# DLRM tower: the gather leaves its own tile by DMA, the stacked high parts go to PSUM, and the rotations are fetched at the start of a turn

### What does this kernel compute?

```python
e = jnp.stack([tbl_0[ids[:, 0]], ..., tbl_38[ids[:, 38]]], axis=1)   # 1024 x 39 x 16
x0, xk = e, e
for idx, (W, b) in enumerate(((w0, b0), (w1, b1), (w2, b2))):        # 128 outputs each
    z = jnp.einsum('bhd,bkd,hks->bsd', x0, xk, W) + b[None, :, None]
    z = jax.nn.relu(z)
    if idx != 2:
        xk = z[:, :64, :]
        direct.append(z[:, 64:, :])
    else:
        direct.append(z)
z = jnp.sum(jnp.concatenate(direct, axis=1), axis=-1)                # 1024 x 256
h = jnp.concatenate([z, dense_ctx], axis=1)
h = jnp.maximum(h @ W_top1 + b_top1, 0.0)                            # 512
h = jnp.maximum(h @ W_top2 + b_top2, 0.0)                            # 256
y = h @ W_top3
```

### Which lines change?

The gathered tile is laid out over 128 partitions with 10 rows of a table each, where it was 117 partitions with 11, and it is double-buffered (`even` and `odd`). SyncE's DMAs write it to DRAM straight from `gathered`; ScalarE's copy to `leaving` is gone. GpSimd's gathers are spread otherwise over the turn (7, 2 and 1 of them). The stacked high part is made by two copies of 64 partitions, the one for the low part's operand into PSUM (bank 7, in the last turn bank 0), and VectorE subtracts that PSUM copy. SyncE issues the write of tile t+2 and the load of its rotations at the beginning of turn t, once unit 0b is formed, and then the five slices of `x0_spread` in the order b, a, c, d, e; before, the rotations came last.

```diff
@@ -22,8 +22,9 @@
 GROUPS = P // FIELDS
 GP = GROUPS * FIELDS
-SLOTS = -(-SAMPLES // GROUPS)
-LAST_SLOTS = SAMPLES - (GROUPS - 1) * SLOTS
+SLOTS = -(-FIELDS * SAMPLES // P)
+FULL = FIELDS * SAMPLES // SLOTS
 ROTATIONS = FIELDS // 2 + 1
 C0 = -(-ROTATIONS // GROUPS)
@@ -104,6 +105,7 @@
 H2 = 256
 CTX = 16
 TOP_LOADS = 11
+WRITES = 3
 M1 = H1 // P
 M2 = H2 // P
 BANK = 512
@@ -124,11 +126,10 @@
         x0_dram = nc.dram_tensor("x0_rows", [1 + TILES * 2 * FIELDS, TILE], F32, kind="Internal").ap()
-        ids_sb = sb("ids_sb", [GP, TILES * SLOTS], I32)
-        offsets_sb = sb("offsets_sb", [GP, SLOTS], I32)
-        rows_sb = sb("rows_sb", [GP, SLOTS], I32)
-        gathered = sb("gathered", [GP, SLOTS * DIM])
-        leaving = sb("leaving", [GP, SLOTS * DIM])
+        ids_sb = sb("ids_sb", [P, TILES * SLOTS], I32)
+        offsets_sb = sb("offsets_sb", [P, SLOTS], I32)
+        rows_sb = sb("rows_sb", [P, 2, SLOTS], I32)
+        gathered = sb("gathered", [P, 2, SLOTS * DIM])
         x0_rep = sb("x0_rep", [GP, TILE])
         prod = sb("prod", [P, RING, UNIT, TILE])
         own_hi = sb("own_hi", [P, UNIT, TILE], F32R)
@@ -203,6 +204,9 @@
         ps0, ps1, ps2 = (ps[:, i, :] for i in range(3))
+        stacked_ps, stacked_ps_end = ps[HALF:P, 7, :], ps[HALF:P, 0, :]
         rep_ps = ps[0:GP, 3, :]
         x1 = ps[:, 4, :]
         x2 = ps[:, 5, :]
@@ -214,11 +218,11 @@
         ids_loaded = sem("ids_loaded")
         rows_ready = sem("rows_ready")
         rows_seen = sem("rows_seen")
-        tile_gathered = sem("tile_gathered")
-        leaving_ready = sem("leaving_ready")
-        x0_written = sem("x0_written")
+        tile_gathered = [sem("tile_gathered_" + half) for half in ("even", "odd")]
+        x0_written = [sem("x0_written_" + half) for half in ("even", "odd")]
         rep_loaded = sem("rep_loaded")
         rep_ready = sem("rep_ready")
+        layer0_seen = sem("layer0_seen")
         rot_loaded = {unit: sem("rot_loaded_" + unit) for unit in ("0a", "0b")}
         spread_loaded = {letter: sem("spread_loaded_" + letter) for letter in SPREAD}
         w0_loaded = sem("w0_loaded")
@@ -234,6 +238,7 @@
         prod_ready = sem("prod_ready")
         half_ready = sem("half_ready")
         hi_ready = sem("hi_ready")
+        stacked_hi_ready = sem("stacked_hi_ready")
         own_lo_ready = sem("own_lo_ready")
         pool_lo_ready = sem("pool_lo_ready")
@@ -271,51 +276,66 @@
                 _, first, end = UNITS[unit]
                 i = POOL_LOWS[0 if t is START else 1].index(unit) % POOL_RING
-                pool.wait_ge(hi_ready, count(HIGHS, t, unit))
+                pool.wait_ge(hi_ready, count(HIGHS, t, unit, (OWN, POOL)))
                 nc.gpsimd.tensor_tensor(pool_lo[:, i, 0:end - first, :], prod[:, slot(t, unit), 0:end - first, :],
                                         pool_hi[:, i, 0:end - first, :].bitcast(F32), ALU.subtract
                                         ).then_inc(pool_lo_ready, 1)
-            def look_up(t):
-                nc.gpsimd.tensor_tensor(rows_sb[:], ids_sb[:, bass.ds(t * SLOTS, SLOTS)], offsets_sb[:],
+            def look_up(tile, half):
+                nc.gpsimd.tensor_tensor(rows_sb[:, half, :], ids_sb[:, bass.ds(tile * SLOTS, SLOTS)], offsets_sb[:],
                                         ALU.add).then_inc(rows_ready, 1)
-                pool.wait_ge(rows_ready, t + 1)
-                pool.sem_inc(rows_seen, 1)
-            def gather(first, end):
+            def gather(tile, half, first, end):
+                if first == 0:
+                    pool.wait_ge(rows_ready, tile + 1)
+                    pool.sem_inc(rows_seen, 1)
                 for j in range(first, end):
                     nc.gpsimd.indirect_dma_start(
-                        gathered[:, DIM * j:DIM * (j + 1)], None, table[:, :],
-                        bass.IndirectOffsetOnAxis(ap=rows_sb[:, j:j + 1], axis=0),
-                    ).then_inc(tile_gathered, 16)
+                        gathered[:, half, DIM * j:DIM * (j + 1)], None, table[:, :],
+                        bass.IndirectOffsetOnAxis(ap=rows_sb[:, half, j:j + 1], axis=0),
+                    ).then_inc(tile_gathered[half], 16)
+            def rows_free(tile, half):
+                pool.wait_ge(x0_written[half], 8 * WRITES * (tile - half))
+            EARLY, MIDWAY = 7, 9
             pool.wait_ge(ids_loaded, 32)
-            look_up(0)
-            gather(0, SLOTS)
-            pool.wait_ge(leaving_ready, 1)
-            look_up(1)
-            gather(0, SLOTS)
+            for tile in range(2):
+                look_up(tile, tile)
+                gather(tile, tile, 0, SLOTS)
+            rows_free(2, 0)
+            look_up(2, 0)
             low_parts(START, "1b")
-            pool.wait_ge(leaving_ready, 2)
-            look_up(2)
-            gather(0, 2)
+            gather(2, 0, 0, SLOTS)
+            rows_free(3, 1)
+            look_up(3, 1)
             low_parts(START, "1d")
-            gather(2, SLOTS)
-            with pool.Fori(0, TILES - 3) as t:
+            gather(3, 1, 0, EARLY)
+            def turn(t, half):
                 low_parts(t, "2b")
-                pool.wait_ge(leaving_ready, t + 3)
-                look_up(t + 3)
-                gather(0, 1)
+                gather(t + 3, 1 - half, EARLY, MIDWAY)
                 low_parts(t, "2d")
                 low_parts(t, "1b")
-                gather(1, 3)
+                gather(t + 3, 1 - half, MIDWAY, SLOTS)
+                rows_free(t + 4, half)
+                look_up(t + 4, half)
                 low_parts(t, "1d")
-                gather(3, SLOTS)
+                gather(t + 4, half, 0, EARLY)
+            with pool.Fori(0, TILES - 5, 2) as t:
+                for half in range(2):
+                    turn(t + half, half)
+            with pool.Fori(TILES - 4, TILES - 3) as t:
+                low_parts(t, "2b")
+                gather(t + 3, 1, EARLY, MIDWAY)
+                low_parts(t, "2d")
+                low_parts(t, "1b")
+                gather(t + 3, 1, MIDWAY, SLOTS)
+                low_parts(t, "1d")
             with pool.Fori(TILES - 3, TILES - 1) as t:
                 for unit in POOL_LOWS[1]:
                     low_parts(t, unit)
@@ -340,14 +360,18 @@
             for b, b_sb in ((b0, b0_sb), (b1, b1_sb), (b2, b2_sb)):
                 sp.dma_start(b_sb[:], b.rearrange("(s a) -> s a", a=1)).then_inc(biases_loaded, 16)
-            def write_x0(tile):
-                sp.wait_ge(leaving_ready, tile + 1)
-                for r in reversed(range(GROUPS)):
-                    n = DIM * (SLOTS if r < GROUPS - 1 else LAST_SLOTS)
-                    sp.dma_start(x0_rows(tile, r * SLOTS * DIM, [[TILE, FIELDS], [FIELDS * TILE, 2], [1, n]]),
-                                 leaving[FIELDS * r:FIELDS * (r + 1), 0:n].unsqueeze(1).to_broadcast([FIELDS, 2, n])
-                                 ).then_inc(x0_written, 16)
+            def write_x0(tile, half):
+                sp.wait_ge(tile_gathered[half], 8 * SLOTS * (tile - half + 2))
+                n = SLOTS * DIM
+                sp.dma_start(x0_rows(tile, 0, [[n, HALF], [FIELDS * TILE, 2], [1, n]]),
+                             gathered[0:HALF, half, :].unsqueeze(1).to_broadcast([HALF, 2, n])).then_inc(x0_written[half], 16)
+                sp.dma_start(x0_rows(tile, HALF * n, [[n, FULL - HALF], [1, n]]), gathered[HALF:FULL, half, :]
+                             ).then_inc(x0_written[half], 16)
+                rest = FIELDS * TILE - FULL * n
+                sp.dma_start(x0_rows(tile, FULL * n, [[rest, 1], [1, rest]]), gathered[FULL:FULL + 1, half, 0:rest]
+                             ).then_inc(x0_written[half], 16)
             def load_rotations(t):
@@ -377,18 +401,17 @@
                 sp.wait_ge(prod_ready, count(FORMED, t, "2" + letter))
                 load_spread(t + 1, letter)
-            def reload_rotations(t, turn, ahead):
-                sp.wait_ge(prod_ready, count(FORMED, turn, "0b"))
-                sp.wait_ge(x0_written, 16 * GROUPS * t + 16 * GROUPS * (ahead + 1))
-                load_rotations(t + ahead)
-            write_x0(0)
-            sp.wait_ge(x0_written, 16 * GROUPS)
+            def reload_rotations(tile, half):
+                sp.wait_ge(x0_written[half], 8 * WRITES * (tile - half + 2))
+                load_rotations(tile)
+            write_x0(0, 0)
+            sp.wait_ge(x0_written[0], 16 * WRITES)
             load_rotations(0)
             for letter in SPREAD:
                 load_spread(0, letter)
-            write_x0(1)
+            write_x0(1, 1)
             for i in range(3):
                 sp.dma_start(ctx_sb[CTX * i:CTX * (i + 1)], ctx_t).then_inc(top_loaded, 16)
                 sp.dma_start(wt1c_sb[CTX * i:CTX * (i + 1)], wt1[2 * P:, :]).then_inc(top_loaded, 16)
@@ -396,17 +419,20 @@
                              (wt2_sb[:], wt2.rearrange("(c p) n -> p c n", p=P)),
```

(63 more changed lines are left out.)

### What does the profiler show before the change?

The page is one execution under the profiler, slowest core; times in us unless marked ns, Lnnn a source line. Parts: engine busy times, 40 slices in busy tenths (PEclk is TensorE's granted clock), DMA queues, the critical chain, the costliest instruction groups (busy, mean ns, idle before and its releaser), DMA issues.

```text
span 1342.5 us, 14145 instructions
## 1 busy us (share of the span) xinstructions
PE 1251.4 (93%) x3892; PEld 725.6 (54%) x3892; DVE 1184.4 (88%) x630; ACT 596.0 (44%) x578; POOL 974.1 (73%) x516
## 2 busy tenths in 40 slices
PE   2789999999999999999998999999999899999999
PEld 1345555555555555555555555555555555555555
DVE  1689999989899999999998999999999899999992
ACT  1234444444444444444443444444444344444462
POOL 6387777777777777877777877877778677777440
PEclk9899999999999999999999999999999999999999
DMA  5966667766666776656677666667766656776600
GB/s 163 218 188 177 176 180 218 220 182 179 167 163 193 220 220 187 184 174 176 172 212 205 185 178 179 172 186 220 218 178 186 180 144 197 220 210 180 183 25 1
DMA packets 72881, 242.03 MB, mean 180 GB/s; under 512 B 18666, under 2 KB 36479, under 8 KB 52746
## 3 DMA queue, kind: packets, MB, share of 16 engines
q1 hardware_dynamic: 61610, 239.25, 63.5%
q0 software_dynamic: 11264, 2.70, 2.4%
HBM read 236.73 MB, written 5.12 MB: 180 GB/s over the span
## 4 chain that ended last, share of the span: by engine, by line
DVE 32%; issue 24%; DMA 18%; POOL 12%; SPq 7%; PE 5%; ACT 2%; DVEq 1%; POOLq 0%; ACTq 0%
DVE prod L462 22%; DMA x_spread<-x_rows 12%; POOL pool_lo L275 6%; POOL gathered L290 5%; SPq L371 5%; DVE own_lo L470 5%; DVE stacked L477 5%; DMA x_rot<-x_rows 3%; DMA x_rows<-leaving 2%; PE ps L624 1%; DMA gathered<-table,rows_sb 1%; ACT stacked L725 1%; PE ps L629 0%; PE ps L631 0%; PE ps L630 0%
## 5 line engine op out<-in xcount | busy, mean ns | idle before, releaser
L462 DVE TENSOR_TENSOR prod<-x_spread,ps 128x2048 f32<-128x2048 f32 (+1 forms) x352 | 719.3, 2089 | 90.6 <-ACT ps L722 64.3
L275 POOL TENSOR_TENSOR pool_lo<-prod,pool_hi 128x2048 fp32r<-128x2048 f32 x128 | 584.0, 4563 | 197.7 <-ACT pool_hi L725 197.5
L624 PE MATMUL ps<-prod,w_sb 128*128 128x512 f32 (+1 forms) x1408 | 641.8, 601 | 18.9 <-DVE prod L462 17.8
L290 POOL DMA_INDIRECT gathered<-table,rows_sb x352 | 382.1, 1086 | 124.7 <-issue 97.2
L624 PEld LDWEIGHTS ps<-prod,w_sb 128*128 128x128 f32 (+1 forms) x1408 | 264.7, 191 | 309.5 <-issue 263.5
L725 ACT ACTIVATE pool_hi<-prod 128x2048 fp32r<-128x2048 f32 x128 | 244.8, 1912 | 304.9 <-DVE prod L462 304.8
L629 PE MATMUL ps<-pool_lo,w_hi 128*128 128x512 f32 x512 | 235.7, 460 | 8.6 <-POOL pool_lo L275 8.4
L631 PE MATMUL ps<-pool_hi,w_hi 128*128 128x512 f32 x512 | 201.8, 394 | 0.0
L630 PE MATMUL ps<-pool_hi,w_lo 128*128 128x512 f32 x512 | 201.0, 393 | 0.0
L725 ACT ACTIVATE own_hi<-prod 117x1536 fp32r<-117x1536 f32 x64 | 108.9, 1701 | 163.8 <-DVE prod L462 163.7
L477 DVE TENSOR_TENSOR stacked<-prod,stacked 64x512 fp32r<-64x512 f32 x64 | 161.0, 2516 | 5.6 <-ACT stacked L725 1.4
(11 more groups left out here) (57 smaller groups left out, 430.4 us busy)
## 6 DMA issues: line engine op xcount, KB each, us to landing
x_spread<-x_rows SPq DMA_DIRECT2D x288, 256.0 KB, 7.2
x_spread<-x_rows SPq DMA_DIRECT2D x128, 512.0 KB, 7.6
x_rot<-x_rows SPq DMA_DIRECT2D x32, 936.0 KB
x_rot<-x_rows SPq DMA_DIRECT2D x32, 702.0 KB
x_spread<-x_rows SPq DMA_DIRECT2D x32, 384.0 KB, 4.4
x_spread<-x_rows SPq DMA_DIRECT2D x64, 192.0 KB, 5.1
x_rep<-x_rows SPq DMA_DIRECT2D x32, 234.0 KB
gathered<-table,rows_sb POOLq DMA_INDIRECT x352, 2.7
```

The lines of the kernel that those rows point to most:

```text
L275: nc.gpsimd.tensor_tensor(pool_lo[:, i, 0:end - first, :], prod[:, slot(t, unit), 0:end - first, :], pool_hi[:, i, 0:end - first, :].bitca ...
L290: nc.gpsimd.indirect_dma_start(gathered[:, DIM * j:DIM * (j + 1)], None, table[:, :], bass.IndirectOffsetOnAxis(ap=rows_sb[:, j:j + 1], ax ...
L462: last = nc.vector.tensor_tensor(prod[0:rows, slot(t, unit), c - first:c - first + m, :], left(rows, c, m), right(rows, c, m), ALU.mult)
L624: mm = nc.tensor.matmul(out_ps, w_native[rows, c - native_first, :], prod[rows, slot(t, unit), c - first, :], start=begin, stop=finish)
```

### What were the times without the change?

| | |
|---|---|
| Time, median of 3 runs | 1343.71 us (1343.3 to 1347.51) |
| Profiled execution: time, span | 1344.36 us, 1342.5 us |
| Granted TensorE clock, mean | 0.991 |
| Busy: TensorE, VectorE, ScalarE, GpSimd | 93%, 88%, 44%, 73% |
| DMA queue of SyncE | 239.25 MB, 63.5% of the 16 engines' span |
| One turn (from one start of the layer-0 products to the next, 620.62 to 659.52 us) | 38.9 us |
| DMA from 620 to 625, from 625 to 630, from 635 to 640 us | 10, 5, 290 GB/s |

### Faster or slower?

New time over old: 1.1189, so slower.

| | before | after |
|---|---|---|
| Time, median | 1343.51 us (1340.69 to 1347.51) | 1507.86 us (1494.9 to 1526.55) |
| Ratio, 95% interval | | 1.1189 (1.1109 to 1.1268) |
| Profiled execution: time, span | 1344.36, 1342.5 us | 1509.59, 1507.8 us |
| Granted TensorE clock, mean | 0.991 | 0.931 |
| Busy: TensorE, VectorE, ScalarE, GpSimd | 93, 88, 44, 73% | 86, 71, 41, 64% |

What follows compares the result with a forecast made beforehand. VectorE and TensorE were taken to share the bound. Stacked parts, x1 and fewer stalls gave 59 us in 31 turns, the start 2: 1343.7 - 59 - 2 = about 1283 us, range 1267 to 1310.

Steps and rivals of the forecast that it cites:

- Step 1: VectorE's stacked subtraction, high part in PSUM: 2.48 us falls to about 0.6 us, 1.9 us twice per turn, 3.8 us.
- Step 2: ScalarE's x1: without the gathered tile's copy it comes earlier, and most of VectorE's 1.9 us wait per turn goes.
- That part of the sum: Stacked parts, x1 and fewer stalls: 1.9 us per turn, 59 us in 31 turns; 2 to 3 us at the start.
- the second stacked copy: On ScalarE: two more half copies, 0.6 us each, twice, were said to fit its idle time.
- Step 3: Rotations moved to where DMA ran 5 to 10 GB/s: 1.87 MB take 6.5 us, slice b lands about as before.
- The rival named in the prediction: Rotations delay slices b and a by 6.5 us; turn grows 0.8 us, about 1369 us; chance of slower 0.04.
- what caps the gain: VectorE alone could gain over 5 us per turn; TensorE can't follow, its three waits being 3.1 us per turn.

### Why was the prediction wrong?

**What was forecast.** 1283 us (1267 to 1310), a gain of 4.5%; measured were 1507.86 us, a loss of 11.9%.

**The main cause.** The rotations' 1.92 MB now stand in the DMA queues directly ahead of the slices of x0 that VectorE needs next. VectorE's waits for those slices grew from 17.8 us in 23 turns (0.8 us per turn) to 297 us in the whole run (9.6 us for each of 31 turns). With the rotations put back behind the slices, and all else of the change kept, the kernel took 1294.34 us, 3.35% less than before the change: the order costs 213 us. With the new order but an eighth of the columns of the two x0_rot loads it took 1277.29 us, so the cost is in what these loads carry. It is not the bytes alone: with the new order and the rotations on 128 partitions in place of 117, which is 9% more bytes, it took 1403.87 us, 104 of the 213 us less.

**Step 1, the stacked subtraction: right.** It was forecast to fall from 2.48 to about 0.6 us because its wait for GpSimd inside the instruction would go; it takes 0.69 us in each of 64 cases, also beside GpSimd's work. The Trainium skill, page "SBUF — State Buffer", section "Who interferes with whom", says that a VectorE instruction with two SBUF inputs contends with a GpSimd instruction that reads SBUF, over a port pair that is locked exclusively, and that with at most one SBUF input there is no such contention. The traces agree: 2478 ns on average with both inputs in SBUF, 692 ns with one in PSUM.

**Step 2, x1 without the wait for gathered rows: right.** It was forecast that without ScalarE's copy of the gathered tile most of VectorE's 1.9 us wait per turn for x1 would go. VectorE waited 43.8 us in 23 turns for x1 before; with the change and the old order of the loads no wait of unit 1a is put down to ScalarE (in the changed kernel itself the longer wait for slice b would hide it). Put to the test apart, the stacked part without the new gather brought the kernel only to 1324.16 us: the chain that ended last then went over GpSimd's subtractions and gathers for 66% of the span. Both parts together, with the old order of the loads, brought 1294.34 us, a ratio of 0.9665 where the forecast was 0.955. That part of the sum (59 us in 31 turns and 2 at the start) was of the right kind and too high: 46.5 us were measured in place of 61. VectorE had new waits there that the sum put at nothing: 20.8 us in 21 turns for the rotations and 18.1 us in 25 cases for the second stacked copy, of which the prediction said that it fits ScalarE's idle time. Removing the gather's copy alone was not run.

**Step 3, the rotations in idle DMA time: wrong, and it decided the sign.** The prediction said that the rotations take 6.5 us at 290 GB/s in a stretch in which the DMA engines moved 5 to 10 GB/s, so slice b would land about when it did (its 1.87 MB are 1872 KB, which is 1.92 MB; that changes nothing). Slice b landed 12.8 us after its issue in place of 6.6. Three things were wrong in it:

- *The idle stretch was not open to them.* Before, the DMA engines were idle for some 10 us, but the new loads are released only by the end of unit 0b, and slice b is issued 5.6 us later. The question was not how long the engines had been idle, but how much of that lay behind the release of the new loads.
- *The rotations go slowly.* When the slices were held back until the rotations had landed, these took 11.9 us from the first issue to the last landing (10.6 to 12.9), nearly twice the estimate. The price stood in the trace of the kernel before: there the last semaphore update of the rotations came 12.5 us after their first issue (10.4 to 13.7 in 23 turns), behind slice e. 290 GB/s was the rate of the slices, which are cut into 128 or 64 or 32 partitions; the rotations have 117. Most often 13 of their packets were in flight, and 16 of the slices'; each of their loads raised its semaphore in 14 updates, and each of the slices' in 16. With 128 partitions it was 16 and 16, and they landed after 10.0 us in spite of 9% more bytes. The Trainium skill, page "DMA: Bandwidth & Descriptors", section "Why a DMA increments its semaphore by 16 and not by 1", says that a transfer is spread over the largest number up to 16 that divides the slowest dimension of both sides. By that rule 117 partitions from 39 fields go over 13 engines, and 128 from 32 over 16. The traces agree: most often 13 packets in flight for the first, 16 for the second.
- *The slices behind them go slowly.* They ran at 297 to 305 GB/s before and at 217 to 225 GB/s in the changed kernel; an 8 KB packet took 453 ns on average before and 557 after. Once the slices wait for empty queues the rate is 295 to 306 GB/s again, and in spite of the added wait the kernel takes 1465.56 us, 42 us less. With the rotations on 128 partitions the packets take 501 ns: about half of the way back.

**The rival named in the prediction came true, and harder.** It priced the delay of slices b and a at 6.5 us and the result at 1369 us. In the turn that was looked at, the delay is 10.3 us more waiting for slices, against which stand 3.6 us from the stacked parts and 2.0 us from x1; with 1.5 us of new short waits that is some 6.3 us more per turn. The mean over all turns is 5.3 us (164 us in 31).

**TensorE limits the turn in another way than forecast.** The prediction held TensorE's work to be what caps the gain. With the rotations behind the slices that fits: TensorE has 34% of the chain that ended last, VectorE 11%. In the changed kernel TensorE first starves (105 us in 23 waits for products between 300 and 1300 us), its granted clock falls from 2.4 to 1.2 GHz after some 5 us without work, and it is then in the chain as well, with 33% of it. In 9 of 20 turns the chain passes the slow stretch, where eight matmuls take 5.69 to 6.71 us in place of 3.59. That is an estimate of 2.1 to 3.1 us in each such turn, at most: no run measured it by itself, and without it another path may bind.

**What stays open.** What makes the packets slow when no engine is left out: with the rotations on 128 partitions, 16 of their packets in flight, the slices still ran at 227 to 229 GB/s in part of the turn. No run separated the depth of the queue from the places in SBUF that are written at once. Nor does a row show by what way rotations on 117 partitions slow the slices behind them.

### What carries over to other kernels?

A load moved forward into idle DMA time is safe only if it has landed by the time the next urgent load is issued: count from the event that releases it to that issue (5.6 us here), and set against it the time that this very transfer takes (12.5 us in the trace before the change), not its bytes at the best rate of another one. Put the load with the slack behind the one with none: the rotations, first needed at the start of the next turn, belonged behind the slices, although VectorE then waits some 0.9 us per turn for them, and that one choice was 1507.86 against 1294.34 us. And look at partition counts such as 117: here such a transfer kept 13 packets in flight in place of 16, and putting it on 128 partitions took 104 us off.

### What did the runs show of the hardware?

- Transfers to 117 partitions kept 13 packets in flight most often, those to 128 partitions 16. Three loads of the first kind, 1.92 MB, took 11.9 us from first issue to last landing with nothing behind them; of the second kind, 9% more bytes, 10.0 us with the slices behind them.
- The rate of unchanged transfers depends on what stands ahead of them: the same slices at 295 to 306 GB/s behind empty queues and at 217 to 225 GB/s behind the rotations.
- After some 5 us without work TensorE's granted clock fell from 1.00 to 0.50, and eight matmuls of 512 columns took up to 6.71 us in place of 3.59.
- The exclusion between VectorE and GpSimd works the other way as well. In the changed kernel GpSimd's addition of 128x10 integers took 2.27 us and ended with VectorE's subtraction of two SBUF inputs; in the next turn it took 0.21 us beside a product, which has one input in PSUM:

```profile
601.04 2.29 DVE L496 TENSOR_TENSOR own_lo<-prod,own_hi 128x2048 fp32r<-128x2048 f32 x1
601.12 2.27 POOL L286 TENSOR_TENSOR rows_sb<-ids_sb,offsets_sb 128x10 int32<-128x10 int32 x1
```
